# Half-swapped keys by copies between partitions instead of a third projection

### What is the reference?

```python
xn = layernorm(x)
q = (xn @ Mq).reshape(B, 8, C, 64)
k = (xn @ Mk).reshape(B, 8, C, 64)
v = (xn @ Mv).reshape(B, 8, C, 128)
att = softmax(q @ k^T / 8, over the queries)
x = x + layernorm(att @ v)
h = silu(x2 @ wg^T) * (x2 @ wu^T)        # x2 = layernorm(x)
x = x + layernorm(h @ wd^T)
```

### What does the change do?

The 16 ks groups go, and with them the eight loads of swapped weights. After the last k group of each quarter of `kT`, two DMAs of SyncE copy its upper 64 partitions into the lower ones of `kTs`, and the other way round. The attention waits for all eight before its second step. The two halves of the v weights get a semaphore each: the first matmul of a v group waits for the first half, the fifth for the second. The w_down units no longer wait for the ks groups.

```diff
-        for dt in range(8):
-            srcs = bass.AP(mk_hbm.tensor, (128 * dt) * 512 + 64,
-                           [[512, 128], [128, 4], [-64, 2], [1, 64]])
-            wks_ld = S.add("gpsimd", lambda g, dt=dt, srcs=srcs: g.dma_start(
-                wks_sb[:, 512 * dt:512 * (dt + 1)], srcs), inc=q_wks, amt=16)
...
-        for q in range(4):
-            for c in range(4):
-                proj_groups.append(("ks", q, c))
...
-                evw = [(s_wT, wdtp0 + u + 1), (s_proj, proj_base + 48)]
+                evw = [(s_wT, wdtp0 + u + 1)]
...
+                wv_lds = []
                 for half in range(2):
...
+                    wv_lds.append(S.add(
+                        "gpsimd", lambda g, dstv=dstv, srcv=srcv: g.dma_start(dstv, srcv),
+                        waits=[(s_proj, proj_base + 16 * (half + 1))],
+                        inc=(q_wv if half == 0 else q_wv1), amt=16))
...
+                if kind == "v" and dt == 4:
+                    waits = [(q_wv1, wv_lds[1])]
...
-            if gi >= 48:
-                wd_tick((gi - 47) / 32.0)
+            if kind == "k" and i2 == 3:
+                kw = [(s_evP, evP_base + 10 + 2 * i1), (s_evPA, evPA_base + 10 + 2 * i1)]
+                S.add("sync", lambda s, i1=i1: s.dma_start(
+                    kTs[0:64, 2048 * i1:2048 * (i1 + 1)],
+                    kT[64:128, 2048 * i1:2048 * (i1 + 1)]),
+                    waits=kw, inc=q_ksw, amt=16)
+                S.add("sync", lambda s, i1=i1: s.dma_start(
+                    kTs[64:128, 2048 * i1:2048 * (i1 + 1)],
+                    kT[0:64, 2048 * i1:2048 * (i1 + 1)]),
+                    inc=q_ksw, amt=16)
+            if gi >= 32:
+                wd_tick((gi - 31) / 32.0)
...
+                        if g == 0 and k == 1:
+                            waits.append((q_ksw, S.cnt[q_ksw]))
```

More of the change, by code:

```diff
@@ L106, in build @@
     q_wv = S.sem("q_wv")
+    q_wv1 = S.sem("q_wv1")
+    q_ksw = S.sem("q_ksw")
     q_wg = [S.sem(f"q_wg{i}") for i in range(2)]
@@ L351, in build @@
                                    [[D, 128], [128 * D, 4], [1, D]])
-                    wv_ld = S.add("gpsimd", lambda g, dstv=dstv, srcv=srcv: g.dma_start(dstv, srcv),
-                                  waits=[(s_proj, proj_base + 16 * (half + 1))],
-                                  inc=q_wv, amt=16)
+                    wv_lds.append(S.add(
+                        "gpsimd", lambda g, dstv=dstv, srcv=srcv: g.dma_start(dstv, srcv),
+                        waits=[(s_proj, proj_base + 16 * (half + 1))],
+                        inc=(q_wv if half == 0 else q_wv1), amt=16))
             slot = gi % 4
@@ L365, in build @@
                     wwait = (q_wk, wk_ld)
[L366 to L369, removed]
                 else:
@@ L374, in build @@
                     rhs = wslot[:, col:col + 512]
-                    wwait = (q_wv, wv_ld)
+                    wwait = (q_wv, wv_lds[0])
                 waits = []
+                if kind == "v" and dt == 4:
+                    waits = [(q_wv1, wv_lds[1])]
                 if dt == 0:
@@ L394, in build @@
                 dst = kT[:, 2048 * i1 + 512 * i2: 2048 * i1 + 512 * (i2 + 1)]
-            elif kind == "ks":
-                dst = kTs[:, 2048 * i1 + 512 * i2: 2048 * i1 + 512 * (i2 + 1)]
             else:
```

### What did one profiled run look like?

One profiled execution on the slowest core, in us unless ns is written; L12 is line 12 of the kernel. 1 busy time (PEld: TensorE's weight loads), 2 busy tenths in 40 slices (PEclk: granted clock), 3 DMA queues, 4 the chain that ended last, 5 costly groups with the idle time before them and its releaser, 6 DMA issues. The chain is left out here.

```text
span 2312.6 us, 36488 instructions; the slowest of 8 cores (2304.9 to 2312.6 us)
## 1 busy us (share of the span) xinstructions
PE 1959.0 (85%) x13120; PEld 1068.2 (46%) x13120; DVE 794.1 (34%) x1673; ACT 880.6 (38%) x1544; POOL 208.0 (9%) x166
## 2 busy tenths in 40 slices
PE   2997888887769995999956998888877999779997
PEld 2443566565435542444423445665653444334443
DVE  6123465655312213221125114656553221131111
ACT  2111887885422212311113118878863111131111
POOL 2011010101101011000130000101010000200002
PEclk9999789898789997899977998898887999979999
DMA  9169000000666504221044200000005220122201
GB/s 200 19 91 147 1 2 2 2 2 1 132 160 139 116 28 139 71 73 55 28 128 45 37 1 1 2 2 2 2 2 176 79 74 19 47 82 73 74 19 55
DMA packets 99915, 134.47 MB, mean 58 GB/s; under 512 B 45472, under 2 KB 49568, under 8 KB 99744
## 3 DMA queue, kind: packets, MB, share of 16 engines
q1 hardware_dynamic: 66464, 102.77, 13.9%
q0 software_dynamic: 33280, 29.37, 9.9%
HBM read 125.83 MB, written 35.65 MB: 70 GB/s over the span
## 5 line engine op out<-in xcount | busy, mean ns | idle before, releaser
L572 ACT ACTIVATE att<-S 128x1024 bf16<-128x1024 f32 x512 | 518.0, 1020 | 112.5 <-PE S L493 110.6
L835 PE MATMUL psG<-x2T,wgT 128*128 128x512 bf16 x1536 | 369.4, 384 | 18.4 <-ACT hT L855 18.4
L846 PE MATMUL psU<-x2T,wuT 128*128 128x512 bf16 x1536 | 364.1, 380 | 0.0
L886 PE MATMUL psD<-wdT,hT 128*128 128x512 bf16 x1536 | 332.2, 379 | 5.8 <-PEq L57 5.8
L858 DVE TENSOR_TENSOR hT<-hT,psU 128x512 bf16<-128x512 bf16 x192 | 131.8, 687 | 530.8 <-PE psU L846 518.3
L855 ACT ACTIVATE hT<-psG 128x512 bf16<-128x512 f32 x192 | 114.5, 597 | 492.2 <-PE psG L835 492.2
L456 PE MATMUL O<-v,att 128*128 128x128 bf16 x4096 | 283.8, 229 | 0.0
L456 PEld LDWEIGHTS O<-v,att 128*128 128x128 bf16 x4096 | 247.7, 103 | 48.2 <-issue 48.2
L835 PEld LDWEIGHTS psG<-x2T,wgT 128*128 128x128 bf16 x1536 | 150.8, 99 | 197.6 <-issue 25.3
L886 PEld LDWEIGHTS psD<-wdT,hT 128*128 128x128 bf16 x1536 | 150.1, 98 | 187.9 <-issue 7.7
L846 PEld LDWEIGHTS psU<-x2T,wuT 128*128 128x128 bf16 x1536 | 150.8, 98 | 183.1 <-issue 3.4
(11 more groups left out here) (86 smaller groups left out, 1176.7 us busy)
## 6 DMA issues: line engine op xcount, KB each, us to landing
wgT<-wgT_scratch SPq DMA_DIRECT2D x36, 512.0 KB, 4.0
wuT<-wuT_scratch SPq DMA_DIRECT2D x36, 512.0 KB, 4.5
x_sb<-x SPq DMA_DIRECT2D x8, 2048.0 KB, 12.6
out<-x_sb SPq DMA_DIRECT2D x32, 512.0 KB, 2.7
wdT<-wdT_scratch SPq DMA_DIRECT2D x2, 6144.0 KB, 36.5
xn_stage<-wd POOLq DMA_DIRECT2D x24, 256.0 KB, 5.3
wdT_scratch<-wks SPq DMA_DIRECT2D x24, 256.0 KB, 5.7
wgst<-wg POOLq DMA_DIRECT2D x24, 256.0 KB, 6.3
```

Of the source, the lines that this page charges most:

```text
L572: S.add("scalar", lambda sc, K=K, att_out=att_out, sl6=sl6, c=c: sc.activation(att_out, Sp[K % 2][:, :], AF.Exp, scale=0.125, accum_out=ac ...
L835: S.add("tensor", lambda tt, wsl=wsl, wcol=wcol, dt=dt, gsl=gsl, c2=c2: tt.matmul(psG[gsl][:, :], wgT_s[wsl][:, wcol + 128 * dt:wcol + 128 ...
L846: S.add("tensor", lambda tt, wsl=wsl, wcol=wcol, dt=dt, gsl=gsl, c2=c2: tt.matmul(psU[gsl][:, :], wuT_s[wsl][:, wcol + 128 * dt:wcol + 128 ...
L886: S.add("tensor", lambda tt, slot=slot, tau=tau, d2h=d2h, ht=ht, Sc=Sc: tt.matmul(psD[slot][tau][:, 512 * d2h:512 * (d2h + 1)], hT[:, 1024 ...
```

### How long did it take before?

| | |
|---|---|
| time, median of 3 runs | 2311.45 us (2310.56 to 2356.55) |
| the profiled execution | 2314.16 us |
| its span, slowest core | 2312.6 us (cores 2304.9 to 2312.6) |
| PE busy | 1959.0 us (85%) |
| ACT busy | 880.6 us (38%) |
| DVE busy | 794.1 us (34%) |
| POOL busy | 208.0 us (9%) |
| mean granted TensorE clock, slowest core | 0.914 |

### Faster or slower?

Change in run time: -1.4%.

The changed kernel takes 0.9863 of the time of the kernel before, with a 95% interval of 0.9849 to 0.9877: about 31.7 us less than 2312.87 us, or 2281 us. Its runs lie between 2279.85 and 2282.14 us, without those in which the cores of one die or of both had a lower clock, which put its plain median at 2316.98 us and which no comparison here uses.

The account below looks back on a forecast made before the run. The prediction took TensorE as the bound where the change acts, with copies and loads hidden under its matmuls. Its terms, -55.4 + 23 + 4 - 3 = -31 us, gave 2280 us, between 2266 and 2292.

Parts of the forecast that it names:

- the swapped-k projection, two batches: Third quarter of the projections: 27.7 us a batch, all on TensorE's path, removed from both batches: -55.4 us.
- wait for the v weights, first batch: At the fifth v matmul, until the second half of the v weights has landed: 12.5 us in the first batch.
- wait for the v weights, second batch: At the fifth v matmul, the same load after the last k matmul: 10.5 us in the second batch.
- half clock after each wait, both: TensorE's restart after each wait for the v weights: 2 us lost to lower clock each, +4 us.
- loads of swapped weights gone: Start of the batches: sixteen small loads go, VectorE runs the layernorm beside them; 3 us allowed, an estimate without a row.
- the four matmuls that can run ahead: Start of the v projection: four matmuls go ahead of the load and are taken off the wait.
- The forecast's reason for the longer first wait: First batch: copies and the first w_down loads share the DMA engines, so 12.5 us against 10.5 in the second.
- The 2 us for each restart: Clock cost per restart, read from the gap at 1388 to 1392 us: 0.50, then 0.99 after a busy 4 us window.
- The way to a slower kernel that the prediction named: v projection, 55 us a batch, at half clock to its end: about 2390 us; slower by over 2%: chance 0.03.
- The copies cost nothing at their end: Swapped halves copied between partitions: nothing needs them before the attention, some 55 us later, so they cost nothing.
- short of 2%: Whole kernel: within 2% had chance 0.86; faster by over 2% had 0.11 and needed a stall of half the size.

### Why was the prediction right?

The main cause of the measured 32 us: TensorE bounds the projection block, and the 256 matmuls that the change removes stood on its path at full length, 27.7 us a batch. The prediction had this mechanism and the two that work against it, a wait for the v weights and the clock that it costs, each with nearly the right size. Not all of the 55 us stayed won, since the second half of the v weights loads into the k weights' buffer and its wait, hidden under those matmuls before, now leaves TensorE idle for 21 us in all. With that load moved to an idle buffer the kernel took about 2256 us instead of 2281, 56 to 58 us under the kernel before by mean span, which is the removed matmuls in full; with the wait alone added to the kernel before it took 22 us more.

Term by term, with what was forecast for each and what the traces gave (us; means of the cores of one profiled execution each):

| term | forecast | measured |
|---|---|---|
| the swapped-k projection, two batches | -55.4 | -55.4: its length in the kernel before |
| wait for the v weights, first batch | +12.5 | +11.1 (9.4 to 12.9 by core) |
| wait for the v weights, second batch | +10.5 | +9.8 (9.6 to 10.2) |
| half clock after each wait, both | +4 | +3.9 (1.3 to 2.9 each) |
| loads of swapped weights gone | -3 | -2.2 up to the first q matmul of the second batch |
| waits of the w_down transposes | not in the sum | -0.6 (mean 12.5 before, 11.9 after) |
| sum | -31 | -33; mean span -34.3, over all runs -32.8, by the ratio -31.7 |

- **The removed matmuls count in full.** That rested on a gapless row of matmuls in the trace before, whose copies and loads stayed hidden. On core 4 the first v matmul came 28.4 us earlier, 0.4 of it from the start of the block, and with the wait gone as well the whole 55 us stayed won.
- **The wait is as long as the load.** The load of 1 MB took 10.2 to 11.6 us from issue to landing before, and with nothing in front of it the wait was 9.4 to 12.9 us. The forecast was 2 us too long over both. It took off the four matmuls that can run ahead, 0.9 us, but the issue starts only 0.7 us after the first of them (115.47 against 114.76 us on core 2), so they save little: there the load landed 12.6 us after its issue and the wait was 12.4 us. The forecast's reason for the longer first wait, that copies between partitions and the w_down loads share the DMA engines, was not fully borne out. With the wait added to the kernel before, which has no such copies, the waits were 10.0 and 8.9 us, so the second is about 1 us shorter without copies and the first is the longer one even so. Which transfer makes it longer, and why half the cores have a first wait of 12.3 us or more and others 9.4 to 10.5, wasn't tried.
- **The clock drop was real and short.** The granted clock was 0.50 in the idle time, and 12 matmuls after it took 3.9 to 5.1 us instead of 2.6. The 2 us for each restart came out well, but had a thin base: the gap that the forecast read them from was a wait of 2.6 us between matmuls of the attention, not one of 10 us. With matmuls of no use in the gap the clock stayed at 1.00 and 21.6 us of them cost no time. The time didn't fall by the 4 us either (mean span over all runs 2273.7 against 2274.4 us): the second batch won 1.8 us back, and the first nothing. The way to a slower kernel that the prediction named, a v projection at half clock throughout, didn't happen: on core 2 the clock was back at 1.00 within about 6 us of the restart.
- **The copies cost nothing at their end.** They land in 3.0 to 8.9 us, and the attention starts some 65 us after the last is issued.
- **The 3 us for the loads at the start had no row behind them, and being near was luck.** The forecast gave no mechanism beyond VectorE running beside them. The runs gave one: while GpSimd issued the eight loads, for 10.7 us, small TENSOR_SCALAR instructions of 0.17 us took up to 1.83 us. Put back alone, the loads lengthened the first group of row tiles of the second batch from 11.7 to 14.2 us and the mean span over all runs by 2.2 us. All of it is in the second batch; in the first they cost nothing that shows.
- **Outside the projection blocks little moved.** From the last v matmul to the end, the two kernels differ by 0.3 us on core 4. Between the first score matmul and the second block the kernel after is 1.6 us shorter, mean of the cores; no run explains that, and it is of the size by which executions differ.

The result stayed short of 2% because of the wait and the clock it costs: the kernel without it is 2.4% faster than the kernel before (2.2 to 2.6%).

### What carries over to other kernels?

When work on the bounding engine is removed, list what was hidden under it, above all loads into a buffer that is freed just ahead. Here each came out at about its full landing time, and the idle time cost 1.3 to 2.9 us of clock besides. Look for a buffer that the same change has left idle; here moving the load there won the wait back, but for about 1 us of longer waits for other loads behind it. To learn whether a gap is a wait or work, fill it with work of no use and see whether the time stays. Compare all runs for it: a single execution made the filled kernel look 2.6 us faster, and three of them made that 0.7.

### What did the runs show of the hardware?

- GpSimd issuing DMAs slows some of VectorE's instructions at once. In the 10.7 us in which it issued eight loads with rows of 64 values, TENSOR_SCALAR of 128x4 took 1.83 and 0.55 us instead of 0.17, and the longest one of 128x1024 1.3 us instead of 0.81 us, while BATCH_NORM_STATS2 stayed at 0.68. The Trainium skill, page "SBUF — State Buffer", section "Who interferes with whom", states that TENSOR_SCALAR can enter a mode that takes the port pair shared with GpSimd, and that whoever comes second is blocked fully. The rows agree that TENSOR_SCALAR is held; whether it was blocked for the whole of one issue, they don't show.
- The clock after short waits came out both ways. In the kernel without the stall (core 6), after a wait of 2.88 us the granted clock was 0.67 in the mean over 126 to 130 us, and after one of 2.27 us it was 0.50 from 140 to 142 us. In the changed kernel (core 2) it stayed at 1.00 through and after a wait of 2.35 us, with TensorE busy before and behind it in all three cases.
- The first wait for the same load differed by core in one execution of the changed kernel: 9.4, 9.4, 9.5, 10.5, 12.3, 12.3, 12.4 and 12.9 us. The second lay between 9.6 and 10.2.
